# Routed experts: computing only the picked token-expert pairs, in 47 gathered blocks of 128 rows

### What does this kernel compute?

```python
t = xf * rsqrt(mean(xf * xf) + EPS) * norm_w           # 1024 x 256
logits = t @ gate_w.T + gate_b                         # 1024 x 16
vals, idx = top_k(logits, 4)
G = zeros((M, E)).at[arange(M)[:, None], idx].set(softmax(vals))
h = einsum('mh,eoh->emo', t, w1) + b1[:, None, :]      # w1: 16 x 512 x 256
a = minimum(h[..., ::2], LIMIT)
b = clip(h[..., 1::2], -LIMIT, LIMIT)
act = a * sigmoid(ALPHA * a) * (b + 1.0)
y = einsum('emi,edi->emd', act, w2) + b2[:, None, :]   # w2: 16 x 256 x 256
x = layernorm(x + x + einsum('me,emd->md', G, y))      # the part returns x + delta
```

### What does the change do?

The token-expert pairs that were picked (4,096) are sorted by expert into blocks of 128 rows; each expert's last block may have empty rows, so at most 47 blocks are needed, and always 47 are computed. A transposed mask, a running sum and four small products give the start of each run of pairs (one sequence, one expert). For each block VectorE and TensorE find its 128 tokens; GpSimd issues an indirect DMA that fetches their rows from HBM (the normalised tokens are stored there first), and another that fetches the weights of the block's expert (128 rows of 6,160 bytes, again for each block). TensorE turns the rows, and both products are plain fp32. Each block's result is stored to HBM. After the last block 32 indirect DMAs fetch the four results of each token, and VectorE adds them to X with their gates. The splits into high and low parts are gone.

```diff
+SLOTS = P
+NBLK = (NT * TOPK - NE) // SLOTS + NE
+ROW = 2 * 512 + 2 * D + 4
+W_SLOTS, X_SLOTS, Y_SLOTS = 6, 4, 3
+AHEAD = 4
...
+            sp.wait_ge(sem("C_t"), at("C_t", NB))
+            sp.dma_start(t_rows.rearrange("(b p) d -> p b d", p=P), t_tok).then_inc(sem("d_trow"), 16)
+            for j in range(NBLK):
+                sp.wait_ge(sem("C_ye"), at("C_ye", j + 1))
+                sp.dma_start(y_rows[j * SLOTS:(j + 1) * SLOTS, :], y_out[:, j % Y_SLOTS, :])\
+                    .then_inc(sem(f"d_yrow{j % Y_SLOTS}"), 16)
...
-            def hidden(k, j):
-                slot, c = j // 2, j % 2
-                for m in range(2):
-                    for part, name in ((0, "ha"), (1, "hb")):
-                        read = "C_lin" if part == 0 else "C_up"
-                        pe.wait_ge(sem(read), at(read, 2 * k + m - 1))
-                        cols, toks = slice((2 * part + m) * P, (2 * part + m + 1) * P), slice(c * CHUNK, (c + 1) * CHUNK)
-                        for kk in range(KD):
-                            for i, (w, t) in enumerate(((w1_hi, tT_hi), (w1_hi, tT_lo), (w1_lo, tT_hi))):
-                                ins = mm(PS[:, 2 * m + part, :], w[slot][:, kk, cols], t[:, kk, toks],
-                                         start=kk == 0 and i == 0, stop=kk == KD - 1 and i == 2)
-                        ins.then_inc(sem("C_" + name), 1)
-            def outputs(k, j):
-                slot, c = j // 2, j % 2
-                pe.wait_ge(sem("C_al"), at("C_al", 2 * k + 2))
-                if j % 2 == 0:
-                    pe.wait_ge(sem("C_wl"), at("C_wl", k + 2))
-                pe.wait_ge(sem("C_acc"), at("C_acc", k - 1))
-                for t in range(4):
-                    for m in range(2):
-                        for i, (x, w) in enumerate(((act_hi, w2_hi), (act_hi, w2_lo), (act_lo, w2_hi))):
-                            ins = mm(bank(4 + 2 * c + t // 2, 2, D)[:, t % 2, :], x[:, c, m, t * P:(t + 1) * P],
-                                     w[slot][:, m, :], start=m == 0 and i == 0, stop=m == 1 and i == 2)
...
+            def rows_of(j):
+                pe.wait_ge(sem("C_oh"), at("C_oh", j + 1))
+                pe.wait_ge(sem("C_id"), at("C_id", j - 1))
+                to = 6 + j % 2
+                ins = mm(PS[:, to, 0:P + 1], hits[:, j % 2, :], run_table, start=True, stop=True)
+                b = j - AHEAD - 2
+                if 0 <= b < NB:
+                    ins = mm(PS[:, to, D:2 * D], gatesT[0:NE, b * P:(b + 1) * P], b2_all[0:NE, :], start=True, stop=True)
+                if b == NB:
+                    mm(PS[:, to, D:D + P], maskT, kept_before, start=True, stop=True)
+                    ins = tr(PS[:, to, D + P:2 * D], run_table[:, 0:P], ident)
+                ins.then_inc(sem("C_rw"), 1)
+            def turn_rows(j):
+                pe.wait_ge(sem(f"d_xrow{j % X_SLOTS}"), 16 * (j // X_SLOTS + 1))
+                pe.wait_ge(sem("C_xc"), at("C_xc", j - 1))
+                to = 2 + j % 2
+                for k in range(KD):
+                    ins = tr(PS[:, to, k * P:(k + 1) * P], x_in[:, j % X_SLOTS, k * P:(k + 1) * P], ident)
+                b = j - 1
+                if 0 <= b < NB:
+                    pe.wait_ge(sem("C_g"), at("C_g", 1))
+                    ins = tr(PS[0:NE, to, D:D + P], gates[:, b, :], ident)
+                ins.then_inc(sem("C_xr"), 1)
+            def hidden(j):
+                pe.wait_ge(sem(f"d_wrow{j % W_SLOTS}"), 16 * (j // W_SLOTS + 1))
+                pe.wait_ge(sem("C_xc"), at("C_xc", j + 1))
+                pe.wait_ge(sem("C_up"), at("C_up", j - 1))
+                for m in range(4):
+                    for k in range(KD):
+                        ins = mm(PS[:, j % 2, m * P:(m + 1) * P], w1_of[j % W_SLOTS][:, k, m * P:(m + 1) * P],
+                                 x_turned[:, j % 2, k, :], start=k == 0, stop=k == KD - 1)
+                ins.then_inc(sem("C_hd"), 1)
+            def outputs(j):
+                pe.wait_ge(sem("C_act"), at("C_act", j + 1))
+                pe.wait_ge(sem("C_ye"), at("C_ye", j - 1))
+                for m in range(KD):
+                    ins = mm(PS[:, 4 + j % 2, 0:D], act_out[:, j % 2, m, :], w2_of[j % W_SLOTS][:, m, :],
+                             start=m == 0, stop=m == KD - 1)
                 ins.then_inc(sem("C_y"), 1)
...
+            pe.wait_ge(sem("C_mk"), at("C_mk", 1))
+            tr(PS[:, 5, 0:P], mask_rows, ident).then_inc(sem("C_mt"), 1)
+            pe.wait_ge(sem("C_cu"), at("C_cu", 1))
+            mm(PS[:, 6, 0:1], earlier, running[:, P - 1:P], start=True, stop=True)
+            mm(PS[:, 6, 1:2], same_expert, running[:, P - 1:P], start=True, stop=True).then_inc(sem("C_lo"), 1)
+            pe.wait_ge(sem("C_nb"), at("C_nb", 1))
+            mm(PS[:, 7, 0:1], lower_expert, blocks_of, start=True, stop=True).then_inc(sem("C_fb"), 1)
+            pe.wait_ge(sem("C_en"), at("C_en", 1))
+            mm(PS[:, 4, 0:NBLK], first_rows, ended, start=True, stop=True).then_inc(sem("C_ej"), 1)
+            for j in range(AHEAD):
+                rows_of(j)
+            turn_rows(0)
+            for j in range(NBLK + 1):
+                if j + AHEAD < NBLK:
+                    rows_of(j + AHEAD)
+                if j + 1 < NBLK:
+                    turn_rows(j + 1)
+                if j < NBLK:
+                    hidden(j)
+                if j > 0:
+                    outputs(j - 1)
...
+            def copy_rows(j):
+                act.wait_ge(sem("C_xr"), at("C_xr", j + 1))
+                act.wait_ge(sem("C_hd"), at("C_hd", j - 1))
+                b = j - 1
+                if 0 <= b < NB:
+                    act.activation(gatesT[0:NE, b * P:(b + 1) * P], PS[0:NE, 2 + j % 2, D:D + P], ACT.Copy)
+                act.activation(x_turned[:, j % 2, :, :], bank(2 + j % 2, KD, P), ACT.Copy).then_inc(sem("C_xc"), 1)
+            def activate(j):
+                act.wait_ge(sem("C_lin"), at("C_lin", j + 1))
+                act.wait_ge(sem("C_act"), at("C_act", j - 1))
+                act.activation(act_gl[:, j % 2, :, :], act_lin[:, j % 2, :, :], ACT.Gelu_apprx_sigmoid)\
+                   .then_inc(sem("C_gl"), 1)
+            def copy_outputs(j):
+                act.wait_ge(sem("C_y"), at("C_y", j + 1))
+                if j >= Y_SLOTS:
+                    act.wait_ge(sem(f"d_yrow{j % Y_SLOTS}"), 16 * (j // Y_SLOTS))
+                act.activation(y_out[:, j % Y_SLOTS, :], PS[:, 4 + j % 2, 0:D], ACT.Copy).then_inc(sem("C_ye"), 1)
...
+            def fetch_weights(j):
+                if j == 0:
+                    pool.wait_ge(sem("C_wi"), at("C_wi", 1))
+                if j >= W_SLOTS:
+                    pool.wait_ge(sem("C_y"), at("C_y", j - W_SLOTS + 1))
+                pool.indirect_dma_start(w_slot[j % W_SLOTS], None, a["experts"],
+                                        bass.IndirectOffsetOnAxis(ap=w_rows[:, j:j + 1], axis=0))\
+                    .then_inc(sem(f"d_wrow{j % W_SLOTS}"), 16)
+            def fetch_rows(j):
+                pool.wait_ge(sem("C_id"), at("C_id", j + 1))
+                if j == 0:
+                    pool.wait_ge(sem("d_trow"), 16)
+                if j >= X_SLOTS:
+                    pool.wait_ge(sem("C_xr"), at("C_xr", j - X_SLOTS + 1))
+                pool.indirect_dma_start(x_in[:, j % X_SLOTS, :], None, t_rows,
+                                        bass.IndirectOffsetOnAxis(ap=token_ids[:, j:j + 1], axis=0))\
+                    .then_inc(sem(f"d_xrow{j % X_SLOTS}"), 16)
+            for j in range(NBLK):
+                if j == 0:
+                    fetch_weights(0)
+                fetch_rows(j)
+                if j + 1 < NBLK:
+                    fetch_weights(j + 1)
+            for i in range(Y_SLOTS):
+                pool.wait_ge(sem(f"d_yrow{i}"), 16 * ((NBLK - i + Y_SLOTS - 1) // Y_SLOTS))
+            for b in range(NB):
+                if b == 0:
+                    pool.wait_ge(sem("C_kp"), at("C_kp", 1))
+                for k in range(TOPK):
+                    pool.indirect_dma_start(y_got[b][:, k, :], None, y_rows,
+                                            bass.IndirectOffsetOnAxis(ap=places[:, NB * k + b:NB * k + b + 1], axis=0))\
+                        .then_inc(sem(got(b)[0]), 16)
...
+            ts(mask, picked[:, :, 0:NE], 3e38, None, ALU.is_equal).then_inc(sem("C_mk"), 1)
+            dve.wait_ge(sem("C_mt"), at("C_mt", 1))
+            link(dve.tensor_copy(maskT, PS[:, 5, 0:P]))
+            dve.tensor_tensor_scan(running, maskT, maskT, 0.0, ALU.add, ALU.max).then_inc(sem("C_cu"), 1)
+            dve.wait_ge(sem("C_lo"), at("C_lo", 1))
+            dve.tensor_copy(run_lo, PS[:, 6, 0:1])
+            link(ts(blocks_of, PS[:, 6, 1:2], 1.0 / SLOTS, (SLOTS - 1.0) / SLOTS - 0.5 + 0.5 / SLOTS, ALU.mult, ALU.add))
+            link(ts(blocks_of, blocks_of, ROUND, None, ALU.add))
+            ts(blocks_of, blocks_of, -ROUND, None, ALU.add).then_inc(sem("C_nb"), 1)
```

(216 more changed lines are left out.)

95 lines of the change are left out of this document (34 added, 61 removed), and 4 rows, old and new, of the table OWNED.

### What did one profiled run look like?

How to read it: one execution, slowest core, us unless ns; L and a number is a source line. 1 busy time by engine, 2 the same in 40 slices (tenths; PEclk the granted TensorE clock), 3 DMA queues, 4 the chain that set the end, 5 groups by cost and what they waited for, 6 DMA issues and landing times. The chain is left out here.

```text
span 1408.9 us, 22571 instructions
## 1 busy us (share of the span) xinstructions
PE 1306.5 (93%) x6550; PEld 953.4 (68%) x6550; DVE 912.1 (65%) x1637; ACT 769.4 (55%) x1920; POOL 617.0 (44%) x594
## 2 busy tenths in 40 slices
PE   7899999999789999999889879979879999999797
PEld 6688877777578888888455535554446667666487
DVE  4356567777556666666589559956856666666432
ACT  2466656766533333333689569945545555555432
POOL 0244434343225554454199239913324444444322
PEclk8899999999789999999989999999989999999999
DMA  8300005000001111110200030020000000000000
GB/s 326 92 2 1 1 31 237 1 1 0 23 24 45 45 45 45 45 45 0 98 24 1 0 120 1 1 90 0 0 1 1 0 0 0 1 0 1 0 11 19
DMA packets 13891, 48.59 MB, mean 34 GB/s; under 512 B 4304, under 2 KB 5472, under 8 KB 11392
## 3 DMA queue, kind: packets, MB, share of 16 engines
q1 hardware_dynamic: 13824, 47.70, 9.4%
HBM read 46.58 MB, written 1.11 MB: 34 GB/s over the span
## 5 line engine op out<-in xcount | busy, mean ns | idle before, releaser
L702 PE MATMUL PS<-parts_sb 128*128 128x512 f32 x768 | 186.9, 400 | 2.8 <-DVE X_sb L2042 2.8
L702 PEld LDWEIGHTS PS<-parts_sb 128*128 128x128 f32 x768 | 145.3, 192 | 35.0 <-DVE X_sb L2042 3.5
L2101 DVE TENSOR_TENSOR_SCAN area_sb<-PS,area_sb 128x512 f32<-128x512 f32 x128 | 154.3, 1223 | 16.2 <-POOL area_sb L1636 6.9
L1636 POOL TENSOR_TENSOR area_sb<-area_sb 128x512 f32<-128x512 f32 x128 | 158.8, 1276 | 2.3 <-DVE area_sb L2101 1.9
L1606 POOL TENSOR_TENSOR parts_sb<-area_sb,parts_sb 128x512 fp32r<-128x512 f32 x64 | 81.4, 1292 | 149.2 <-ACT parts_sb L1254 149.2
L829 PE MATMUL PS<-area_sb,consts_sb 128*128 128x512 f32 x256 | 132.0, 600 | 0.0
L1685 POOL TENSOR_TENSOR area_sb<-area_sb,small_sb 128x1024 f32<-128x1024 f32 x32 | 73.8, 2306 | 118.2 <-DVE small_sb L2188 117.4
L821 PEld LDWEIGHTS PS<-consts_sb,area_sb 128*128 128x128 f32 x512 | 65.8, 145 | 87.7 <-issue 58.8
L1548 POOL TENSOR_TENSOR area_sb<-area_sb 128x256 f32<-128x256 f32 x65 | 48.1, 740 | 158.6 <-DVE area_sb L1862 158.6
L1248 ACT ACTIVATE area_sb<-area_sb 128x512 f32<-128x512 f32 x64 | 40.4, 632 | 128.6 <-DVE area_sb L2007 128.6
L716 PEld LDWEIGHTS PS<-parts_sb 128*128 128x128 f32 x768 | 96.2, 191 | 4.6 <-POOL parts_sb L1606 2.0
(11 more groups left out here) (309 smaller groups left out, 2949.3 us busy)
## 6 DMA issues: line engine op xcount, KB each, us to landing
area_sb<-w SPq DMA_DIRECT2D x16, 512.0 KB, 3.6
area_sb<-b_rows SPq DMA_DIRECT2D x8, 1024.0 KB, 5.9
area_sb<-w SPq DMA_DIRECT2D x16, 256.0 KB, 3.7
area_sb<-a_wqnT SPq DMA_DIRECT2D x1, 2048.0 KB, 11.6
area_sb<-a_wout SPq DMA_DIRECT2D x1, 2048.0 KB, 18.4
area_sb<-b_wo SPq DMA_DIRECT2D x1, 2048.0 KB, 13.4
area_sb<-e_wq SPq DMA_DIRECT2D x1, 2048.0 KB, 13.5
area_sb<-e_wo SPq DMA_DIRECT2D x1, 2048.0 KB, 20.7
```

Of the source, the lines that this page charges most:

```text
L702: ins = mm(PS[:, 2 * m + part, :], w[slot][:, kk, cols], t[:, kk, toks], start=kk == 0 and i == 0, stop=kk == KD - 1 and i == 2)
L1636: pool.tensor_tensor(drive[:, m, :], dtu[:, m, :], b_rep[s // 4][:, s % 4, :], ALU.mult)\
L2101: dve.tensor_tensor_scan(state[:, MD * (s % 2) + m, :], PS[:, 4 + i % 2, :], drive[:, m, :], 0.0, ALU.mult, ALU.add).then_inc(sem("D_h"), 1)
```

### How fast was the old version?

| | |
|---|---|
| time, median of 3 runs (lowest to highest) | 1410.62 us (1410.29 to 1413.6) |
| profiled execution: time, span | 1410.66 us, 1408.9 us |
| granted TensorE clock, mean share of full | 0.962 |
| busy: TensorE, its weight loads | 1306.5 us (93%), 953.4 us |
| busy: VectorE, ScalarE, GpSimd | 912.1, 769.4, 617.0 us |
| DMA | 48.59 MB, all issued by the SyncE queue |

### What happened to the run time?

Faster: a run takes 4.5% less time than it did.

The changed kernel takes 1349.28 us (median of 4 runs, 1344.36 to 1352.34) against 1412.05 us for the kernel before on the same chip: a ratio of 0.9553 (95% interval 0.9518 to 0.9588), 62.8 us less. That lies in the predicted range; the forecast was 1,380 us, so the gain is about twice the one forecast.

A forecast was written before the change was run, and what follows sets the result against it. TensorE was taken to bound the expert stage; 15 us head, 193 us blocks and 35 us tail made 243 us against 279, 36 us less, about 1,375 us, stated as 1,380 for a colder clock, range 1,340 to 1,455 us.

The forecast's parts named there:

- TensorE sets the pace of the blocks: Expert stage: TensorE was taken as the limit, computing 6,016 rows instead of 16,384, each product in plain fp32.
- 3.7 us of TensorE for a block: Expert blocks: eight products of 128 columns, two of 256, the run table and two transposes, 2.12 + 1.03 + 0.27 + 0.31 us.
- 0.4 us on top of it: Expert blocks: TensorE, VectorE and transfers so close would not overlap perfectly, so 4.1 us a block instead of 3.7.
- 3.3 us of VectorE: Expert blocks: about ten short VectorE operations a block, perhaps 0.3 us each, plus waits between dependent ones.
- 3.2 us of transfers: Expert blocks: weights, rows and results, 1.05 MB a block, moved at 326 GB/s.
- Block term: Expert stage: all blocks at 4.1 us each, 193 us in the sum.
- 279 us for the stretch before: Expert stage of the old kernel: the time that the changed kernel's 243 us was set against.
- A head of 15 us: Ahead of the blocks: serial mask, transpose, scan, four small products and first gathers, estimated at 15 us.
- A tail of 35 us: After the blocks: last store, 32 gathers at 1.2 us each, half exposed, plus latency and sums, about 35 us.
- colder clock: In the tail: an allowance that moved the forecast from about 1,375 to 1,380 us.
- The way to the other side: Indirect transfers at 2.5 us of GpSimd: blocks 235 us, tail 80, time near 1,460 us; slower was given 0.26.

### Why was the prediction right, and where its sum was off?

The main cause of the outcome: the expert part computes 6,016 rows instead of 16,384, and that shortens the stretch of its products from 286.3 to 160.7 us, by 125.6 us; half of this is given back by what the routing brings with it, 15.2 us ahead of the products and 47.9 us behind them. With all rows computed in plain fp32 and no routing the kernel took 1470.84 us, 61 us more than before, so the change from three split products to a plain one is a cost, and the rows that are no longer computed bring the gain.

- **TensorE sets the pace of the blocks: right,** with VectorE close behind it. In the steady part a block takes 3.09 us and TensorE's four groups fill it without a gap. With 41 of 47 fetches of weights left out, the DMA share fell from 0.97 to 0.31, and the kernel took 1353.23 us, no less than the changed kernel's 1349.28 us.
- **3.7 us of TensorE for a block: too high.** This is the step that failed most. The prices (0.265 us for a plain product of 128 columns, 0.52 us for 256, half of 1.03 us for 512) were a group's busy time divided by its products, and that counts the end of a group's last record, which the next group overlaps. The attention of the kernel before shows it, at a granted clock of 1.00:

```profile
103.62 1.03 PE L620 MATMUL PS<-area_sb 128*128 128x256 f32 x4
104.48 1.05 PE L593 MATMUL PS<-area_sb 128*128 128x128 f32 x8
105.47 0.65 PE L610 MATMUL PS<-area_sb 128*64 128x256 f32 x4
```

  The two products of 256 columns are busy for 1.03 us, or 0.52 each, but the next group starts 0.86 us after them: 0.43 each, which is also their price in the changed kernel (0.87 us for two). The four of 128 columns are busy for 1.05 us, or 0.26 each, and take 0.99 us from start to start, 0.25 each; in the changed kernel eight in a row take 1.79 us, or 0.224 each. The run table and the transposes take 0.44 us instead of 0.58 us. The sum is 3.10 us. The Trainium skill ("FP8 and Floating Point Precision", section TensorE Precision Notes) says that true fp32 makes four passes through the array. The runs come near that: with all rows in plain fp32, eight products of 512 columns take 6.87 us from their start to the next group's (500.07 to 506.94 us), 0.86 us each, against 5.54/24 = 0.231 us for an fp32r product in the kernel before (657.97 to 663.51 us), 3.7 times as much.
- **0.4 us on top of it, because three loads so close will not overlap perfectly: near in size, by luck.** The steady blocks lose nothing: they take what TensorE's groups take. The mean block takes 3.42 us, 0.3 us more, because eight blocks carry the bias (3.86 to 3.98 us), four wait for VectorE (3.97 to 4.70 us) and the first runs at a lower clock (4.38 us). The loads are close, though lower than the 3.3 us of VectorE and 3.2 us of transfers that were forecast: with 0.9 us of a block's products left out the kernel fell by 13 us only, to 1336.1 us, since VectorE then set a pace of 2.92 us and four of the early blocks became slower. With two VectorE operations left out as well a block came to 2.71 us, with the DMA at 400 GB/s. Block term in all: 193 us forecast, 160.7 us measured.
- **279 us for the stretch before: 7 us short.** It was cut where the last wide matmul started; the second product ran on until 671.5 us, 286.3 us after the first one.
- **A head of 15 us: right,** 15.2 us; but no row stood behind the estimate, so this is in part luck.
- **A tail of 35 us: right up to the next stage, short by a wait inside it.** A gather costs GpSimd 1.25 us from issue to issue (1.2 was estimated, before any indirect transfer had been seen, so this too is in part luck), and 32.7 us pass until the next stage can start. Inside that stage 15.2 us more are lost. About 5.5 us of them are the clock: TensorE, idle for 32.7 us, was granted half of it (1.2 GHz; 0.51 from 583 to 600 us), so that the stage's first product took 10.18 us where it had taken 7.11 us, and after another wait its third took 5.46 us where it had taken 3.60 us. For a colder clock the forecast had allowed 5 us beside its sum. The rest, a wait of 9.48 us, was not counted: VectorE waits for the gathers of the second half and adds them up ahead of the stage's own work. With half of the gathers and additions the kernel took 1322.09 us, 27 us less. No run changed that order alone.
- **The way to the other side, 2.5 us for an indirect transfer: did not happen.** At 1.25 us each, two a block are 2.5 us and hide below TensorE's 3.09 us.

So the forecast sum gave a gain of 36 us (31 with its allowance for the clock). The blocks were 32 us cheaper and the old stretch 7 us longer than in it, the tail 13 us dearer, and 1 us more lies outside the change in the two traces: 36 + 32 + 7 - 13 + 1 = 63 us, and 62.8 us were measured. The main mechanism was right; the forecast gain was half the measured one, mainly through the price of a product.

### What carries over to other kernels?

Where TensorE sets the pace, as here, count rows times price, then price the serial pieces that routing adds at both ends: nothing overlapped them here, and they took back half of the gain. Take the price of a pipelined operation from the start of its group to the start of the next one, not from busy time divided by count: in the changed kernel the busy times of the block's groups add up to 182 us in a stretch of 161 us. Look at the second and third load too: with TensorE at 3.09, VectorE at 2.92 and gathers at about 2.5 to 2.7 us a block, 0.9 us less TensorE work a block brought 13 us, while half as many gathers in the tail brought 27 us.

### What did the runs show of the hardware?

An indirect DMA held GpSimd for the same time whether its 128 rows had 1 KB or 6,160 bytes each (medians 0.944 and 0.942 us, and about 0.30 us until the next one started). What differed was the landing: a median of 5.8 and 7.1 us after the issue among the blocks of the changed kernel. The load counts in it as well: rows of 1 KB landed 2.7 us after the issue in the tail, where the DMA share was about 0.3. The Trainium skill ("Perfetto Trace Analysis", section DMA Instruction — SWDGE (GPSIMD)) says that the profiled end of such an instruction is the end of descriptor generation and not of the transfer. The 0.94 us beside landings of 2.7 to 7.1 us agree with that. Three gathers of the tail that were issued while VectorE ran 13 additions in a row (582.7 to 588.0 us) held GpSimd for 1.20, 1.28 and 2.07 us in place of 0.95; that the additions caused this was not tested.

Gathers of weights and rows, with the stores of results beside them, kept the DMA at 400 GB/s for 40 us in the run with half of the first product and a shorter search, more than the 326 GB/s of the loads in the first 35 us of the kernel before.
